# Two transformer layers with top-2 experts: the start, the routing, the expert tiles and the hand-over to the local attention rewritten

**Profiler page.** One profiled execution on the slowest core, in us unless ns is written; L12 is line 12 of the kernel. 1 busy time (PEld: TensorE's weight loads), 2 busy tenths in 40 slices (PEclk: granted clock), 3 DMA queues, 4 the chain that ended last, 5 costly groups with the idle time before them and its releaser, 6 DMA issues.

```text
span 989.1 us, 22041 instructions
## 1 busy us (share of the span) xinstructions
PE 814.3 (82%) x6408; PEld 597.8 (60%) x6408; DVE 655.6 (66%) x1977; ACT 591.5 (60%) x1784; POOL 526.9 (53%) x606
## 2 busy tenths in 40 slices
PE   3699999999998864883663579999799999999874
PEld 2467777777768863772550246666576666666563
DVE  4277777777775755443672467888678888887453
ACT  2188887878771002662441268888788878877640
POOL 3164444444443664335842677777767777776210
PEclk9999999999999955996795699999999999999895
DMA  7443344433420071331100000000000000000000
GB/s 156 170 162 146 143 151 153 150 143 146 154 83 2 28 250 54 100 95 54 46 14 11 1 1 1 2 2 2 33 11 0 16 16 0 1 1 2 13 11 22
DMA packets 62301, 62.90 MB, mean 64 GB/s; under 512 B 13995, under 2 KB 50334, under 8 KB 62110
## 3 DMA queue, kind: packets, MB, share of 16 engines
q1 hardware_dynamic: 60190, 57.95, 17.6%
q0 software_dynamic: 2048, 4.20, 1.5%
HBM read 17.55 MB, written 23.00 MB: 41 GB/s over the span
## 4 chain that ended last, share of the span: by engine, by line
PE 62%; DVE 9%; issue 8%; ACT 7%; POOL 7%; SPq 3%; DMA 2%; DVEq 1%; POOLq 1%; ACTq 0%
PE psum L1379 6%; PE psum L1116 6%; PE psum L1139 5%; PE psum L1160 5%; PE psum L1149 5%; PE psum L1129 4%; PE psum L1437 4%; PE psum L1499 4%; PE psum L1393 3%; ACT scratch L1018 3%; POOL big L732 3%; PE psum L1459 3%; PE psum L1284 3%; PE psum L1293 2%; PE psum L1448 2%
## 5 line engine op out<-in xcount | busy, mean ns | idle before, releaser
L642 POOL TENSOR_TENSOR scratch<-scratch 128x256 f32<-128x256 f32 (+1 forms) x128 | 105.7, 826 | 151.2 <-DVE scratch L1607 146.6
L1018 ACT ACTIVATE scratch<-psum,scratch 128x128 f32<-128x128 f32 x256 | 113.8, 459 | 47.9 <-DVE scratch L1944 46.1
L873 ACT ACTIVATE scratch<-psum,scratch 128x256 f32<-128x256 f32 x256 | 117.7, 472 | 8.3 <-DVE scratch L1625 8.0
L775 POOL TENSOR_TENSOR big<-big 128x512 f32<-128x512 f32 x64 | 81.2, 1268 | 77.8 <-DVE big L1925 77.8
L784 POOL TENSOR_TENSOR scratch<-scratch,mhalf 128x16 f32<-128x16 f32 x32 | 93.0, 2906 | 19.1 <-DVE scratch L1931 19.1
L1379 PE MATMUL psum<-wqkv,scratch 128*128 128x512 f32 x128 | 74.1, 663 | 19.4 <-DVE big L1925 14.6
L1916 DVE TENSOR_REDUCE scratch<-big 128x8 f32<-128x512 f32 x64 | 43.7, 683 | 61.8 <-ACT big L992 61.7
L1116 PE MATMUL psum<-scratch 128*128 128x256 f32 x256 | 67.9, 389 | 8.2 <-DMA scratch<-xT 7.1
L863 ACT ACTIVATE scratch<-psum,scratch 128x256 f32<-128x256 f32 x64 | 30.3, 473 | 63.8 <-PE psum L1116 63.7
L992 ACT ACTIVATE big<-psum 128x512 f32<-128x512 f32 x64 | 38.5, 602 | 47.0 <-PE psum L1379 47.0
L1139 PE MATMUL psum<-scratch 64*128 64x128 f32 (+1 forms) x512 | 60.0, 354 | 1.1 <-ACT scratch L873 1.1
(11 more groups left out here) (271 smaller groups left out, 2223.8 us busy)
## 6 DMA issues: line engine op xcount, KB each, us to landing
routed_in<-zfill SPq DMA_DIRECT2D x64, 256.0 KB, 2.2
scratch<-w_qkv SPq DMA_DIRECT2D x64, 193.0 KB, 2.2
scratch<-xT SPq DMA_DIRECT2D x64, 128.0 KB, 2.1
scratch<-routed_in SPq DMA_DIRECT2D x47, 64.0 KB, 1.8
routed_out<-scratch SPq DMA_DIRECT2D x47, 64.0 KB, 1.7
big<-in_L_ffn_W SPq DMA_DIRECT2D x1, 2048.0 KB, 9.0
wqkv<-in_L_ffn_wqkv SPq DMA_DIRECT2D x2, 512.0 KB
big<-in_L_ffn_b SPq DMA_DIRECT2D x1, 1024.0 KB, 13.0
```

The costliest lines, as they stand in the source:

```text
L642: pool.tensor_tensor(y, y, rs[s][:, t, :].unsqueeze(2).to_broadcast([P, 2, n]), ALU.mult).then_inc(b_p, 1)
L775: pool.tensor_tensor(qk[s][t][:, j * INNER:(j + 1) * INNER], t1[i % 2], t2[i % 2], ALU.add).then_inc(f_add, 1)
L873: last = act.activation(pr[s][:, t, h, :], scores_of(s)[:, h, t * S:(t + 1) * S], ACT.Exp, bias=nb[s][:, 2 * t + h:2 * t + h + 1], accum_o ...
L1018: last = act.activation(p1[k][:, h, t, :], bank(h)[:, t * P:(t + 1) * P], ACT.Exp, bias=nb1[k][:, h, t:t + 1], scale=rq8[s][:, t, 2 * a + ...
```

**Starting point.**

- median of 3 runs: 990.14 us (989.78 to 991.21)
- profiled execution: 990.84 us, span 989.1 us
- TensorE busy (matmul): 814.3 us, 82%
- VectorE, ScalarE, GpSimd busy: 655.6, 591.5, 526.9 us
- chain that ended last: PE 62%, DVE 9%, issue 8%, ACT 7%, POOL 7%, SyncE's queue 3%, DMA 2%

**Reference program.**

```python
# 1. attention, 16 heads of 64; outside the causal part a score is 0, not minus infinity
x = layernorm(resid_pre); q, k, v = W_Q x, W_K x, W_V x
pattern = softmax(where(causal, q k / 8, 0)); mid = resid_pre + pattern v W_O
post = mid + layernorm(mid)
# 2. experts: 16 of them, the 2 best of a row, weights normalised; hidden size 256
logits = x Wr; w, idx = top_k(softmax(logits), 2); w = w / sum(w)
y = x + sum over the two of w * (gelu(x W1[e]) W2[e])
# 3. similarities of the rows of a sequence
counter = softplus(sum(relu(normed normed^T)) W1); out = [x, counter] W2
# 4. twice: local attention, 8 heads, windows of 64 and one back, rotary, l2-normalised q and k; then a gated FFN of 341
```

**Patch.** One diff in four places.

- **Start.** The meeting of all engines after the first stage is gone (later counts go down by one phase). The turned rows use banks 4, 5, 7 and 4 and their copies count in xt_done. VectorE's zeroing of zfill and of the score banks comes before its wait for the input. Slots 0 to 3 read w_qkv0 and xT in place. The matmuls for the value bias, for the total and for its product with W_O move into slots -4, -3 and -2. SyncE waits for the turned rows right after the biases, stages pairs 4 to 7, and only then issues the 17 rows and 15 loads; the fills of pairs 0 to 3 come behind them.
- **Routing.** `rank(c)` starts from the row that `rank(c - 1)` ended with (VectorE copies it out in `place`), by one matmul with the identity.
- **Expert tiles.** SyncE reads 24 row numbers into registers before it waits for the sent rows. Outputs are put two tiles at a time. TensorE turns three tiles ahead with three banks, up has two banks, xtT four and the second weights six buffers; VectorE takes a tile and copies second weights one turn earlier.
- **Hand-over.** GpSimd arrives by a small memset in place of a drain; VectorE does the four clears; GpSimd drains after its first copy_x.

```diff
+EARLY_ROWS = 24
+TURN_BANKS, UP_BANKS, DOWN_BANKS = (0, 1, 6), (2, 3), (4, 5, 7)
+        START_BANKS = (4, 5, 7, 4)
         def others_arrived(eng, n):
-            eng.wait_ge(phase_done, 4 * n)
+            eng.wait_ge(phase_done, 4 * (n - 1))
+        def in_place(g):
+            return isinstance(g, int) and g < 4
+        def weights_of(g, r):
+            return w_qkv0[:, g, :] if in_place(g) else wst[r]
+        def rows_of_slot(g, r):
+            return xT[:, 0:S] if in_place(g) else xst[r]
+        carried = [ebase[:]] + [from_scratch(NE) for i in range(NC - 1)]
...
 # SyncE
+            sp_.wait_ge(xt_done, NC)
+            sp_.wait_ge(qkv_in, 6 * 16)
+            sp_.wait_ge(b_zero, 1)
+            def stage(b, a, g, s):
+                if later(g - 7):
+                    sp_.wait_ge(b_v, g - 3)
+                    sp_.wait_ge(b_qksb, g - 3)
+                sp_.dma_start(wst[s][:], w_qkv0[:, a, :]).then_inc(staged[s], 16)
+                sp_.dma_start(xst[s][:], xT[:, bass.ds(b * S, S)]).then_inc(staged[s], 16)
+                fill(g)
+            for a in range(4, PAIRS0):
+                stage(0, a, a, a % 4)
             sp_.wait_ge(rows_zero, 2)
...
-            sp_.wait_ge(phase_done, 4)
-            for a in range(PAIRS0):
-                stage(0, a, a, a % 4)
+            for g in range(4):
+                fill(g)
...
             sp_.wait_ge(d_route, MAPPED)
+            rows_of = [sp_.value_load(tile_row[0:1, j:j + 1]) for j in range(EARLY_ROWS)]
             sp_.wait_ge(d_sent, 2 * NT * 16)
-                row = sp_.value_load(tile_row[0:1, j:j + 1])
+                row = rows_of[j] if j < EARLY_ROWS else sp_.value_load(tile_row[0:1, j:j + 1])
-            def put(j):
-                sp_.wait_ge(d_out, j + 1)
-                sp_.dma_start(od[j * P:(j + 1) * P, :], otile[j % 4]).then_inc(o_tile[j % 4], 16)
+            def put(j, n):
+                sp_.wait_ge(d_out, j + n)
+                sp_.dma_start(od[j * P:(j + n) * P, :].rearrange("(t p) d -> p t d", p=P),
+                              otile[:, j % 6:j % 6 + n, :]).then_inc(o_tile[j // 2 % 3], 16)
-                if j >= XB:
-                    put(j - XB)
+                if j >= XB and (j - XB) % 2:
+                    put(j - XB - 1, 2)
+            put(TILES - 1, 1)
...
 # GpSimd
-            end_phase(pool, 1)
...
-            end_phase(pool, 3)
-            for s in range(2):
-                pool.memset(hT[s][64:P, 0:1], 0.0)
-                pool.drain()
-            pool.memset(ssx[:], 1e-24)
-            pool.drain()
-            pool.memset(hg[64:P, 2, :], 1.0)
-            pool.drain().then_inc(const_ready, 1)
+            pool.memset(zrow[:], 0.0).then_inc(phase_done, 1)
+            others_arrived(pool, 3)
...
                 pool.tensor_copy(xc[:], stream[:, bass.ds(m * TB, TB), :]).then_inc(f_xc, 1)
+                if not later(m):
+                    pool.drain()
...
 # TensorE
-            end_phase(pe, 1)
             pe.wait_ge(qkv_in, 6 * 16)
+            pe.wait_ge(xt_done, 1)
+            def bias_of_values():
+                pe.wait_ge(bv_ready, 1)
+                pe.wait_ge(wo_in, 16)
+                pe.wait_ge(xt_done, 2)
+                for a in range(PAIRS0):
+                    mm = pe.matmul(bank(5)[:, 0:D], bv_wide[:, a, :], w_o0[:, a, :],
+                                   start=(a == 0), stop=(a == PAIRS0 - 1))
+                mm.then_inc(bo_ps, 1)
+                pe.wait_ge(b_zero, 1)
+            def values_total():
+                pe.wait_ge(outside_dve, XSUM)
+                for a in range(PAIRS0):
+                    mm = pe.matmul(bank(4)[:, a * B:(a + 1) * B], w_qkv0[:, a, 2 * P:3 * P], xsum, start=True, stop=True)
+                mm.then_inc(outside_pe, 1)
...
                 if slot_live(g + 4): project(g + 4, r, q + 1)
+                if isinstance(g, int) and g == -4:
+                    bias_of_values()
                 if slot_live(g + 3): scores(g + 3, 1 - s)
+                if isinstance(g, int) and g == -3:
+                    values_total()
+                if isinstance(g, int) and g == -2:
+                    values_out()
                 if slot_live(g + 2): project_v(g + 2, (r + 2) % 4)
                 if slot_live(g): values(g, r)
-                if isinstance(g, int) and g == -3:
-                    values_out()
...
-                pe.matmul(ranks, ones[:], ebase_share[:].unsqueeze(1).to_broadcast([P, blocks, NE]), start=True, stop=False,
+                    pe.wait_ge(d_route, placed(c - 1))
+                pe.matmul(ranks, ident[:], carried[c].unsqueeze(1).to_broadcast([P, CH + 1, NE]), start=True, stop=False,
-                for t in range(c * CH):
-                    pe.matmul(ranks, ones[:], sel[:, t, :].unsqueeze(1).to_broadcast([P, blocks, NE]), start=False, stop=False,
...
             turn_tile(1)
+            turn_tile(2)
             up(0)
             for j in range(TILES):
-                if j + 2 < TILES:
-                    turn_tile(j + 2)
+                if j + 3 < TILES:
+                    turn_tile(j + 3)
...
 # VectorE
+            dve.memset(zfill[:], 0.0)
+            for s in range(2):
+                dve.memset(scores_of(s)[:, :, P:S], 0.0)
+            dve.drain().then_inc(b_zero, 1)
             dve.wait_ge(x_in, 16)
...
+                if c + 1 < NC:
+                    dve.tensor_copy(carried[c + 1], bank(c % 2)[:, CH * NE:(CH + 1) * NE])
...
             take_tile(0)
+            take_tile(1)
+            second_weights(2)
             for j in range(1, TILES + 2):
-                if j < TILES:
-                    take_tile(j)
+                if j + 1 < TILES:
+                    take_tile(j + 1)
                 if j >= 2:
                     out_tile(j - 2)
-                if j + 1 < TILES and of_dve(j + 1):
-                    second_weights(j + 1)
+                if j + 2 < TILES and of_dve(j + 2):
+                    second_weights(j + 2)
...
             end_phase(dve, 3)
-            dve.wait_ge(const_ready, 2)
+            for s in range(2):
+                dve.memset(hT[s][64:P, 0:1], 0.0)
+            dve.memset(ssx[:], 1e-24)
+            dve.memset(hg[64:P, 2, :], 1.0)
+            dve.drain().then_inc(const_ready, 1)
             dve.sem_inc(f_x, B)
```

More of the change, by code:

```diff
@@ L283, in build_program @@
         xtile = [from_scratch(D) for i in range(XB)]
-        xtT = [from_scratch(P) for i in range(3)]
+        xtT = [from_scratch(P) for i in range(4)]
         w1s = [from_scratch(WROW) for i in range(3)]
-        w2s = [from_scratch((KE + 1) * D) for i in range(4)]
+        w2s = [from_scratch((KE + 1) * D) for i in range(6)]
         gE = [from_scratch(KE, P) for i in range(3)]
-        otile = [from_scratch(D) for i in range(4)]
+        otile = from_scratch(6, D)
         base = x0
@@ L291, in build_program @@
         x_tile = [sem(f"x_tile{i}") for i in range(XB)]
-        o_tile = [sem(f"o_tile{i}") for i in range(4)]
+        o_tile = [sem(f"o_tile{i}") for i in range(3)]
         MAPPED, RETURNS = 2 * NC + 1, 2 * NC + 2
@@ L665, in _ @@
             pool.memset(top2[:], ABSENT)
-            pool.drain().then_inc(c_top, 1)
+            pool.drain().then_inc(c_x0, 1)
             def ln_rstd(c, which):
@@ L725, in _ @@
             pool.wait_ge(d_route, RETURNS)
-            for i in range(4):
-                pool.wait_ge(o_tile[i], 16 * len(range(i, TILES, 4)))
+            for i in range(3):
+                pool.wait_ge(o_tile[i], 16 * len(range(i, (TILES + 1) // 2, 3)))
             def gather(b):
@@ L1079, in _ @@
             pe.wait_ge(rows_in[0], 16 * N_ROWS[0])
[L1080 removed]
+            pe.transpose(bank(6)[:, 0:P], vrows[0][:], ident[:]).then_inc(vec_ps, 1)
             for c in range(NC):
                 pe.wait_ge(a_xn, c + 1)
+                if c == 3:
+                    pe.wait_ge(xt_done, 1)
                 for t in range(CH):
[L1085 removed]
+                    mm = pe.transpose(bank(START_BANKS[c])[:, t * P:(t + 1) * P], xn[:, c * CH + t, :], ident[:])
                 mm.then_inc(a_tr, 1)
[L1087 to L1101 removed]
+            pe.wait_ge(qkv_in, 6 * 16)
+            pe.wait_ge(xt_done, 1)
+            def bias_of_values():
[12 more added lines that the diff above has]
+                mm.then_inc(outside_pe, 1)
             def values_out():
@@ L1110, in project @@
             def project(g, r, turn):
-                pe.wait_ge(staged[r], (turn + 1) * 32)
+                w, x = weights_of(g, r), rows_of_slot(g, r)
+                if not in_place(g):
+                    pe.wait_ge(staged[r], turn * 32)
                 if later(g):
@@ L1280, in up @@
                 pe.wait_ge(d_xT, j + 1)
-                if j >= 3:
-                    pe.wait_ge(d_g, j - 2)
+                if j >= 2:
+                    pe.wait_ge(d_g, j - 1)
                 for kt in range(KE):
```

(19 more changed lines are left out.)

99 lines of the change are left out of this document (37 added, 62 removed).

**Outcome.** Run time went down by 2.9%.

The changed kernel takes 963.93 us (median of 5, 956.51 to 964.51), the kernel before 990.42 in the same comparison: ratio 0.971, interval 0.968 to 0.974. That is faster, and inside the range, but 6.7 us above the forecast of 957.2.

What follows compares the result with a forecast made beforehand. TensorE was taken to bound the long stretches, with its waits in four others touched by the diff. Gains 14.5 + 2.7 + 0 + 11.2 + 4.5 = 32.9 gave 957.9 from 990.84, 957.2 against the median; range 951 to 970.

Steps and rivals of the forecast that it cites:

- Start: Kernel start: first projection at about 18.7 us instead of 35.65, gaining 14.5 us (5.7 if all at the lower clock).
- the forecast for the first values: Kernel start: first values of a slot at 33.6 us, before 47.25, if the clock is higher after the bias.
- Routing: Last ranking: 24 matmuls become 2, issued before the choice is known; gain 2.7 us, between 1.5 and 3.3.
- Registers: Before the wait for sent rows: 24 early loads take 7.4 us, nothing won or lost; bounds 0.7 won, 5 lost.
- Rival C: Before the first fetch: the 24 loads are in the way, 5 us by the slowest row, 962.2; chance 0.04.
- Expert tiles: Tile loop: 18 tiles at 1.02 and 26 at 1.08 make 46.4 instead of 57.6; gain 11.2 us, bounds 13.2 and 3.
- the loop through SyncE: Expert tiles: put waits for output, next fetch stands behind that put; 3.9 us for four early tiles, 4.2 with the load.
- the signs of being wrong: Projections of 2 us beyond 30 us, TensorE waiting for fetched tiles, GpSimd's first addition waiting for its drain.
- rival A: Expert tiles: the loop meets its next wait at 1.24 us a tile, 3 us gained for 11.2, 965.4; chance 0.12.
- Drain: Hand-over to local attention: of GpSimd's 5.43 us in a drain, 4.5 go (4 to 5).
- cover: Hand-over: moved drain ends at about 530.8, GpSimd's next work comes at 532.0; 1.2 us between, beyond it every microsecond counts.
- Rival E: Expert tiles: TensorE keeps the lower clock, 2.04 us a tile, 32.1 us more, 1000.5 in all; chance 0.02.

Runs made afterwards that it cites:

- experiment 6: Changed kernel with eight buffers of fetched tiles in place of six and no register loaded early (EARLY_ROWS 24 to 0): 956.76 us, ratio 0.9653.
- experiment 2: Changed kernel with eight buffers of fetched tiles in place of six, each fetch issued two tiles earlier: 957.37 us, ratio 0.9667.
- experiment 5: Changed kernel with the tile loop of before and eight buffers of fetched tiles: 968.36 us, ratio 0.9776.
- experiment 9: Changed kernel with eight buffers of fetched tiles and extra unused matmuls, cut to TensorE's waits at the local attention's start and in its last six steps: 943.83 us, ratio 0.9518.
- experiment 4: Changed kernel with GpSimd's drain and four clears back at the hand-over to the local attention: 965.00 us, ratio 0.9750.

**Why the prediction was right and where it failed.**

**Start: right in kind, 2 us too small.** Its parts came as listed, and the forecast for the first values (33.6 if the clock rose after the bias) was passed by 2.2 us, mostly because it rose within it (2.44 for the bias where 3.79 was put); 15.83 us were gained by then, near the bound of 15.6 for the bias at the higher level. Another 0.9 comes behind: slot 0's probabilities are turned 3.92 us after the first values, 4.83 before. SyncE issued the first copy of its loop at 46.6 us (46 forecast) and TensorE never waited for a staged copy.

**Routing: right.** 2.7 forecast, 2.7 and 2.8 found.

**Registers: right, no gain.** 24 loads took 7.5 us, and the first fetch came 7.93 us behind the map, 0.12 later than before (7.80 in experiment 6, without them). The Trainium skill, page "DMA: Bandwidth & Descriptors", section "Latency and other measured facts", has such a load at no less than some 600 ns. The trace disagrees again: 0.262 to 0.490 us each. Rival C is out.

**Expert tiles: the step that failed.** The step said 18 tiles at 1.02 and 26 at 1.08. Measured, by the prediction's own count of 44: 57.6 - 5.0 = 52.6, 1.20 a tile, 1.16 by the second profile. VectorE's order was read rightly: the 0.41 went, and with early fetches the tile part gives what was forecast (experiments 2 and 5). What failed is the term for the loop through SyncE: 0.5 + 0.2 + 1.8 + 1.4 = 3.9 us for four tiles, added up from medians, as if every fetch landed 1.8 us after its issue. Against 4 x 1.01 the sum of 3.9 to 4.2 leaves no slack, and without slack a late transfer is a wait at once. Fetches landed up to 3.6 us after issue (2.9 before), a fetch's issue took up to 1.62, a put's up to 1.59. In the loop shown, the fetch was issued 0.89 us behind the output (0.7 was put) and landed 3.0 us later (1.8 was put). Five such waits make 5.6 of the 6.2 us that are missing in the first profile. The maxima of the earlier trace rows, 0.789 and 1.312 and 2.9, had shown such a scatter; I used them nowhere. Why single transfers take 3 us stays open, and so does whether single puts would have left slack enough. TensorE waiting for fetched tiles stood among the signs of being wrong, and it came. It is rival A's mechanism, at 1.16 to 1.20 instead of its 1.24 us a tile, and rival A's 965.4 is nearer to the median than the forecast. With the slack of two more buffers the step's number comes true: 67.0 - 11.2 = 55.8 forecast, 54.0 to 56.9 measured.

**Drain: right.** 4.5 forecast; 4.7 and 4.1 by the stretch, 4.7 by the first copy (6.04 to 1.36), 5.0 by undoing it. Its cover was worked out as 1.2 us and is 1.2 us.

**What was not in it.** The two last stretches move by several us with the clock, from one execution to the next, and no term or bound of the prediction spoke of that. Its sum for the profiled execution, 957.9, and that execution's 956.5 agree by luck: 6.2 too much for the tiles, 2.3 too little for the start, and 5.7 in the last stretch that nobody forecast. Rival E, the expert tiles at the lower clock, is out: 0.94 in that stretch, as before, and 0.93 in the second profile.

**What stays open.** How much of the last stretch's gain belongs to the change. Two profiles of it show 113.8 and 115.3 us, the seven others with the same code there 116.6 to 119.5; its neighbours in the experiments differ from it in the time at which they reach the stretch. I can't tell an effect of that time from chance.

**What to carry to other kernels.**

When a loop through a queue adds up to the tile time itself, price it by the maxima of its issue and landing rows, or buy the slack first: here two more buffers were worth 4.7 us, as much as the whole hand-over. Read an edit's worth stage by stage between instructions that both kernels have, in two profiles; one profile's agreement with a sum can be the cancelling of two errors. Where TensorE waits in stretches at the lower granted clock, matmuls without use that fit the wait can be worth a good deal: here 13.5 us, more than any of the four edits but the start. Bursts longer than the wait gave back at the start of the local attention what the clock gave.

**What the runs showed of the hardware.**

The granted clock is not the same in two executions of one kernel: the five runs of the changed kernel have means of 0.917 to 0.935, and the shortest is the one with the highest. The Trainium skill, page "TensorE: Matmul & The Clock Gate", section "Part 1: The HAM clock gate", says that the slow clock is the resting state and that activity lifts it. These runs agree: 0.50 at the start of the local attention, where TensorE waits over 2 us ahead of each projection, and 1.00 in the same place with its waits filled. What that is worth in this kernel: experiment 9 stands 13.5 us by the medians, 1.5% by the ratios, below the same kernel without the extra matmuls (experiment 2).

GpSimd's drain after the batches takes 6.08 us where the engines meet (before, and in experiment 4) and 5.72 behind the first copy (in the profiles of the changed kernel): moving it covered it and hardly shortened it. What it waits for isn't shown.
